# Row gathers of a pairwise-interaction tower, issued tile by tile behind a wait for the tile before

## What was changed

The function `landed(c, t)` names the semaphore and the count that say that the tile before tile t of chunk c has arrived. GpSimd waits for that ahead of the 8 gathers of every tile but the very first. Before, gathers were issued back to back, except where a ring slot had to come free.

```diff
+        def landed(c, t):
+            if not t:
+                c, t = c - 1, T
+            t -= 1
+            if t < FT:
+                return first_gathered[t], (c + 1) * 2 * SUB * 16
+            return rows_gathered[(t - FT) % GRING], (ring_use(c, t) + 1) * 2 * SUB * 16
...
                     elif ring_use(c, t):
                         tile = c * (T - FT) + t - FT - GRING
                         pool.wait_ge(rows_transposed,
                                      tile // (T - FT) * TSTEPS + (tile % (T - FT) + FT) // 2 + 1)
+                    if c or t:
+                        pool.wait_ge(*landed(c, t))
                     for e in (0, 1):
                         for s in range(SUB):
```

## What the kernel has to compute

```python
# 40 tables of 1000 to 125000 rows x 64; ids (2048, 40); W (780, 64, 64)
e = jnp.stack([tbl_f[ids[:, f]] for f in range(40)], axis=1)     # (2048, 40, 64)
vi, vj = e[:, i_idx, :], e[:, j_idx, :]                          # 780 pairs i < j
viW = jnp.einsum('bpd,pde->bpe', vi, W)
z = jnp.einsum('bpe,bpe->bp', viW, vj)
h = jnp.concatenate([z, dense_ctx], axis=1)                      # (2048, 796)
h = jnp.maximum(h @ W_top1 + b_top1, 0.0)                        # 512
h = jnp.maximum(h @ W_top2 + b_top2, 0.0)                        # 256
y = h @ W_top3                                                   # (2048, 1)
```

## The kernel as it stood

| | |
|---|---|
| time, median of 3 | 1376.21 us (1376.17 to 1376.31) |
| the profiled execution | 1377.17 us, span 1375.4 us |
| TensorE matmuls | 1306.2 us busy, 95% |
| VectorE | 927.2 us, 67% |
| GpSimd | 605.4 us, 44% |
| gathers, 640 in all | 944 ns each |
| `first_fields`, issue to landing | 2.4 us |
| chain that ended last | PE 93%, POOL 4% |

### Profiler output for the unedited kernel

How to read it: one execution, slowest core, us unless ns; L and a number is a source line. 1 busy time by engine, 2 the same in 40 slices (tenths; PEclk the granted TensorE clock), 3 DMA queues, 4 the chain that set the end, 5 groups by cost and what they waited for, 6 DMA issues and landing times.

```text
span 1375.4 us, 16787 instructions
## 1 busy us (share of the span) xinstructions
PE 1306.2 (95%) x7024; PEld 461.5 (34%) x7024; DVE 927.2 (67%) x803; ACT 77.8 (6%) x97; POOL 605.4 (44%) x647
## 2 busy tenths in 40 slices
PE   1299999999999999999999999999999999999998
PEld 0133333333333333333333333333333333333333
DVE  0158788888665667787765666788876566788860
ACT  0000000000000000000000000000000000000001
POOL 6777737751354457766755775277630000000000
PEclk9889999999999999999999999999999999999999
DMA  4122212211112222221212222122211111111001
GB/s 151 27 64 66 73 63 65 84 57 65 48 54 70 67 69 80 65 81 59 64 57 83 72 73 85 48 64 82 62 51 52 52 54 52 53 46 52 1 1 42
DMA packets 36180, 84.42 MB, mean 61 GB/s; under 512 B 12421, under 2 KB 12421, under 8 KB 36105
## 3 DMA queue, kind: packets, MB, share of 16 engines
q1 hardware_dynamic: 11520, 52.43, 11.1%
q0 software_dynamic: 20560, 21.34, 6.8%
q10 hardware_dynamic: 4024, 9.58, 2.2%
HBM read 83.30 MB, written 0.01 MB: 61 GB/s over the span
## 4 chain that ended last, share of the span: by engine, by line
PE 93%; POOL 4%; issue 2%; DMA 1%; ACT 0%; DVEq 0%; DVE 0%; POOLq 0%
PE u L476 52%; PE zacc L491 27%; PE tacc L531 7%; PE u L450 3%; POOL first_fields L291 2%; POOL gathered L291 2%; PE tacc L534 2%; PE u L531 1%; PE u L534 1%; PE tacc L538 1%; DMA index<-ids 0%; ACT h L348 0%; DMA gathered<-tbl,index 0%; DVEq L186 0%; ACT z L350 0%
## 5 line engine op out<-in xcount | busy, mean ns | idle before, releaser
L408 DVE TENSOR_TENSOR prod<-u,emb 128x1024 f32<-128x1024 f32 x800 | 927.0, 1218 | 407.4 <-PE u L476 407.4
L476 PE MATMUL u<-emb,weights 64*128 64x512 f32 x3200 | 754.5, 607 | 1.2 <-ACT emb L317 1.2
L291 POOL DMA_INDIRECT gathered<-tbl,index x512 | 483.1, 944 | 360.9 <-PE u L450 211.0
L476 PEld LDWEIGHTS u<-emb,weights 64*128 64x128 f32 x3200 | 290.5, 187 | 434.7 <-issue 213.4
L491 PE MATMUL zacc<-prod,band 128*32 128x512 f32 x3200 | 391.9, 599 | 1.6 <-DVE prod L408 1.6
L491 PEld LDWEIGHTS zacc<-prod,band 128*32 128x32 f32 x3200 | 85.2, 109 | 279.3 <-DVE prod L408 146.4
L291 POOL DMA_INDIRECT first_fields<-tbl,index x128 | 120.9, 944 | 44.1 <-issue 38.7
L531 PE MATMUL tacc<-z,w12s 128*128 128x512 f32 (+1 forms) x196 | 97.4, 618 | 4.7 <-ACT h L348 4.7
L317 ACT ACTIVATE emb<-u 128x1024 f32<-128x1024 f32 x40 | 41.0, 1025 | 614.9 <-PE u L450 614.9
L531 PEld LDWEIGHTS tacc<-z,w12s 128*128 128x128 f32 (+1 forms) x196 | 33.2, 189 | 69.1 <-issue 59.5
L450 PE MATMUL u<-ident,first_fields 128*128 128x128 f32 x64 | 11.0, 318 | 42.7 <-DMA first_fields<-tbl,index 42.7
(11 more groups left out here) (17 smaller groups left out, 17.8 us busy)
## 6 DMA issues: line engine op xcount, KB each, us to landing
weights<-w_pairs SPq DMA_DIRECT2D x80, 640.0 KB
gathered<-tbl,index POOLq DMA_INDIRECT x512
w12s<-w_top ACTq DMA_DIRECT2D x16, 448.0 KB, 3.5
first_fields<-tbl,index POOLq DMA_INDIRECT x128, 2.4
w12s<-w_top ACTq DMA_DIRECT2D x8, 256.0 KB, 2.7
index<-ids POOLq DMA_DIRECT2D x1, 320.0 KB, 6.6
z<-dense ACTq DMA_DIRECT2D x4, 32.0 KB, 1.7
y<-ysb ACTq DMA_DIRECT2D x4, 2.0 KB
```

The source lines that it names most:

```text
L291: pool.indirect_dma_start(out=to, out_offset=None, in_=tables[2 * t + e], in_offset=bass.IndirectOffsetOnAxis(ap=index[:, col:col + 1].bit ...
L408: nc.vector.tensor_tensor(prod[:, (c * len(COLUMNS) + m) % PRING, :, :], products, x, ALU.mult).then_inc(prod_ready, 1)
L476: last = nc.tensor.matmul(u[:, b, h, :], weights[half, w:w + P], x, start=True, stop=True)
```

## Timing with the edit

The kernel now needs 1.3% more time.

| | before | after |
|---|---|---|
| time, median | 1376.41 us (1376.17 to 1377.53, 6 runs) | 1393.75 us (1393.05 to 1396.44, 6 runs) |
| the profiled execution | 1377.17 us, span 1375.4 us | 1392.84 us, span 1391.0 us |
| TensorE matmuls | 1306.2 us, 95% | 1309.4 us, 94% |
| VectorE | 927.2 us, 67% | 927.5 us, 67% |
| GpSimd | 605.4 us, 44% | 605.3 us, 44% |

Slower by 17.3 us, ratio 1.0129 (95% interval 1.0116 to 1.0142), where 12.0 us (1388.4) were forecast, with 1391.5 us as the upper end of the range. Of the six runs four lie between 1393.05 and 1393.87 us, two at 1396.3 and 1396.4.

The account below looks back on a forecast made before the run. TensorE was taken to bound nearly everything, GpSimd's gathers only the first 90 us. 1376.2 + 10.2 (tile 7 later) + 2 (tile 9) = 1388.4 us, 8 times in 10 between 1385.5 and 1391.5.

Parts of the forecast that it names:

- where it is paid, and where not: All 79 waits: each adds 1.45 us per tile, on the path only while TensorE starves for gathers early in the run.
- tile 9 becomes the last tile it starves for: First chunk: tile 9 lands only at 122.6 us, TensorE ready at 120.3, about 2 us more; tile 11 lands ahead of its turn.
- later waits vanish in GpSimd's idle time: Later tiles: GpSimd waits for ring slots anyway, 18.25 us at one place, which swallows 2.9 us more per two tiles.
- the period: GpSimd's gathers of one tile: 11.47 us per tile instead of 10.0, 1.45 more; tile 7 lands 10.2 us later.
- the landing was taken as equally quick for every tile: First tile's last gather issued at 16.97, TensorE starts on it at 19.44; the resulting period was applied up to tile 11.
- one price for all waits: GpSimd ahead of each tile's first gather: the usual 0.30 us of preparation after the wait ends.
- the clock: TensorE's clock, which longer idling might keep low a little longer, may add 1 or 2 us beyond the sum.

## Looking back

### Why the prediction was right in kind and short in size

**The main cause.** GpSimd fetches a tile with eight gathers 1.25 us apart and now issues nothing while the last of them lands. A tile (two of the 40 fields, numbered 0 to 19 in each quarter, or chunk, of the batch) takes 11.3 us instead of 10.0, and up to 126 us TensorE runs out of tiles again and again: its matmuls are busy for 54.5 us of that time. With the waits ahead of tiles 1 to 9 of the first chunk alone the kernel took 1394.26 us, against 1377.27 for the kernel before in the same series; with the other 70 alone it took 1377.69. Nine of 79 waits are the whole cost. The prediction had 1388.4 us and a range up to 1391.5; 1393.75 were measured, so the cost came where it was expected and was larger.

**Right: where it is paid, and where not.** The prediction said that the path is touched only while TensorE starves, that tile 9 becomes the last tile it starves for, and that later waits vanish in GpSimd's idle time. In the trace after, tile 9 is that last one, and from the transposes of tiles 10 and 11 to the end 1238.4 us pass, against 1238.5 before.

**Right: the period.** The prediction put the next gather 0.30 us behind the landing and a tile at 11.47 us; over the first six tiles it is 11.35. Over nine tiles that is 1.1 us less than the sum had, so the terms that it lacked are larger than the 3.5 us by which it missed tile 9. The Trainium skill says in "DMA: Bandwidth & Descriptors", section "Anatomy of one DMA", that about 2.0 us of a DMA are a fixed cost, most of it completion rather than setup. The trace agrees in size, with 2.4 us from issue to landing of a gather of 128 rows; how that splits into setup and completion no run here shows.

**Wrong: the landing was taken as equally quick for every tile.** This is the larger of two terms that were mis-sized. The prediction gave every tile the landing of the first one, 19.44 us less 16.97 for its last gather's issue, and so the same period, and had tile 9 at 122.6 us; TensorE reached it at 126.06. At 85.28 us, 0.2 us behind the last gather of tile 6, a 640 KB load of pair matrices is issued, and GpSimd's idle time ahead of the next tile is 4.24 us instead of 1.64; ahead of tile 9, where the next load goes out at 111.64 us, it is 3.08. The two excesses, against 1.64 and against the 2.21 ahead of tile 8, are 2.6 + 0.9 = 3.5 us. With these two loads cut to a tenth (and stale matrices after them) both were gone and tile 9 was reached at 123.01. In time, the cut was worth 2.9 us between two kernels with filler work on TensorE (1394.38 to 1391.51 us), and little over 1 us between two without it (1394.26 us with the early waits alone, 1393.15 us with all waits and the cut). The run whose trace shows tile 9 at 123.01 took 1391.42 us, the fastest of its four; why the other three gained less stays open. In the kernel without the waits the same cut is worth nothing, 1377.08 against 1377.27 us: there nobody waits for these landings. The Trainium skill, in "DMA: Bandwidth & Descriptors", says under "SWDGE vs HWDGE vs iDMA" that each DMA engine takes turns between the queues that GpSimd's and the other engines' transfers feed. The late landings agree with that; no run here shows the turns themselves.

**Wrong: one price for all waits.** The prediction put the same 0.30 us of preparation behind every wait. From tile 8 on a tile's first gather stands behind two waits, for a free slot of the buffer ring and for the landing, and starts 0.7 us behind the landing instead of 0.2 (102.16 against 101.44 at tile 8; 76.35 against 76.14 at tile 6). That is 0.5 us on each of tiles 8 and 9. The first three tiles of the second chunk, which have no ring slot to wait for, start again after 1.71, 1.69 and 1.62 us of idle time, so it goes by the number of waits and not by the place in the run. With the landing's wait put first (in the kernel with both loads cut and filler work on TensorE) the 0.5 us were gone and the time fell from 1391.51 to 1390.13 us; two tiles explain 1.0 of these 1.4 us, and the clock, full behind tile 9 in that trace only of the two, may hold the rest. Why the order matters to GpSimd was not tried.

**Roughly right: the clock.** The prediction allowed 1 to 2 us for a TensorE clock that stays low a little longer, in its range and not in its sum. TensorE's granted clock is 0.50 (1.2 GHz) behind the idle time ahead of tile 7, which is hidden in the wait for tile 9; behind tile 9 nothing hides it. The stretch from there to the transposes of tiles 10 and 11 takes 25.93 us at full clock, 26.93 in the profiled run with the nine early waits alone and 27.57 in that with the small loads, but 25.93 in the profiled run of the changed kernel. So it is paid in some runs and not in others, up to 1.6 us as seen. Filler transposes (work that TensorE repeats while it waits) did not stop it there: in the changed kernel with fillers the stretch took 27.13 us. Behind tile 7 the clock was full in one kernel with 20 fillers and both loads cut (12 matmuls in 2.85 us after 1.84 us of idle time, against 4.54 us after 1.94 us in the kernel before), but there the wait for tile 9 hides the gain. With the small loads the median over before was 15.9 us without fillers and 13.9 with them, which speaks for some use of them, but the profiled runs of both had the low clock behind tile 9, so the clock's share is bounded by these rows and not settled.

**The sum.** For the profiled run of the changed kernel: TensorE starts on the first tile at 19.6 us; nine periods of 11.35 make 121.7; 3.5 us for the loads and 1.0 for the second waits make 126.2, and tile 9 was reached at 126.06. Tiles 10 and 11 come 15.7 us late, and the span grows by 15.6. With both loads cut and the waits turned round (and fillers) it was 12.03 us in the trace and 12.6 in the median; that this meets the forecast so closely is in part luck, since the forecast had 1.1 us too much for its periods, and that trace has a start 0.5 us later and 0.5 us more idle time ahead of tile 7.

The median grew by 17.3 us and the profiled run by 15.7, because the profiled run of before lies 0.8 us above its median (1377.17 against 1376.41) and that of after 0.9 below (1392.84 against 1393.75). The slowest runs of the changed kernel, 1396.2 to 1396.4 us, have a mean granted clock of 0.989 against 0.990 in the others, which agrees with more time at the low clock; and in the profiled run of 1395.99 us, with fillers, a landing was caught by a load a little worse, with 4.36 us of idle time ahead of tile 9. How much each has in the runs at 1396 us stays open, since those were not profiled.

### What to carry to other kernels

Look first at which of many equal waits stand where the consumer starves: here 9 of 79, all in the first tenth of the run. A wait for a DMA costs the landing as it is at that moment, so look for every other transfer that is issued near it, and do not take the median latency of a quiet stretch. When GpSimd has two waits ahead of a gather, put the one that comes last in time first and see in the trace whether the idle time shrinks. And compare medians with medians: here the profiled runs alone would have hidden 1.6 of 17.3 us.

### What the runs showed that was not expected

- The order of two waits ahead of one gather matters on GpSimd: 2.2 us of idle time ahead of a gather with the landing's wait last, 1.7 with it first.
- A 640 KB load issued 0.2 us behind a gather of 128 rows held its landing back by 2.6 us. A later landing looks the same, but was not tested by a cut: 5.03 us of idle time at 605.55 us, behind a last gather at 599.58 and a load at 599.39. TensorE did not wait for it.
- 36 filler transposes took 4.09 us and 12 took 1.47, yet TensorE's clock was low behind the idle time that remained wherever that was 2.27 to 3.45 us, in all three kernels with fillers. Behind 1.84 us it was full.
- Without fillers 2.51 us of idle time ahead of tile 9 brought the half clock in one trace (with the loads cut), and 2.04 us did not in another (the changed kernel).
